# First stage reordered: three chunks of q, k and v block by block beside the layer norm, and a ring of twelve weight pieces

**Profiler page.** How to read it: one execution, slowest core, us unless ns; L and a number is a source line. 1 busy time by engine, 2 the same in 40 slices (tenths; PEclk the granted TensorE clock), 3 DMA queues, 4 the chain that set the end, 5 groups by cost and what they waited for, 6 DMA issues and landing times.

```text
span 1159.0 us, 14429 instructions; the slowest of 8 cores (1157.6 to 1159.0 us)
## 1 busy us (share of the span) xinstructions
PE 1126.4 (97%) x5376; PEld 511.8 (44%) x5376; DVE 640.0 (55%) x597; ACT 268.5 (23%) x292; POOL 86.0 (7%) x170
## 2 busy tenths in 40 slices
PE   3899999999999999999999999999999999999997
PEld 2444444444444444444444444444444444444443
DVE  5641311367646673766467557656673656355565
ACT  4543333311131113111211221122112211121111
POOL 1010000000000000000000000000000000000000
PEclk9999999999999999999999999999999999999999
DMA  9565222244333343343333334344332225554603
GB/s 238 128 138 100 38 37 37 37 82 74 55 69 59 56 81 56 55 82 60 68 55 63 65 55 80 57 73 64 55 73 37 37 37 118 90 105 76 103 38 109
DMA packets 36436, 85.17 MB, mean 73 GB/s; under 512 B 5520, under 2 KB 5648, under 8 KB 36368
## 3 DMA queue, kind: packets, MB, share of 16 engines
q0 software_dynamic: 23040, 41.95, 25.4%
q1 hardware_dynamic: 13328, 42.29, 13.7%
HBM read 117.52 MB, written 8.65 MB: 109 GB/s over the span
## 4 chain that ended last, share of the span: by engine, by line
PE 96%; DMA 3%; DVE 0%; issue 0%; POOL 0%; ACT 0%; SPq 0%; DVEq 0%; ACTq 0%; POOLq 0%
PE slot L313 81%; PE slot L271 14%; DMA ring<-w 2%; DMA xt<-x 1%; PE aux L281 1%; PE aux L263 0%; POOL ring L574 0%; DVE xnT L439 0%; DVE abuf L523 0%; DVE abuf L527 0%; SPq L211 0%; ACT vA L367 0%; ACT std L352 0%; DVE rstd L432 0%; DVE nmr L434 0%
## 5 line engine op out<-in xcount | busy, mean ns | idle before, releaser
L313 PE MATMUL slot<-xnT,ring 128*128 128x512 bf16 x4096 | 885.2, 379 | 1.0 <-ACT vA L367 1.0
L313 PEld LDWEIGHTS slot<-xnT,ring 128*128 128x128 bf16 x4096 | 400.6, 98 | 484.7 <-issue 1.9
L388 ACT ACTIVATE Cb<-slot,bt 128x1024 bf16<-128x1024 f32 x112 | 124.8, 1114 | 661.7 <-PE slot L313 661.7
L487 DVE SCALAR_TENSOR_TENSOR mask<-slot,bt,Mx 128x1024 uint16<-128x1024 f32 x112 | 143.7, 1283 | 165.7 <-PE slot L313 165.7
L500 DVE COPY_PREDICATED Fg<-mask,Cb 128x1024 bf16<-128x1024 uint16 x112 | 137.4, 1226 | 161.6 <-ACT Cb L388 161.6
L271 PE MATMUL slot<-xnT,ring 128*128 128x512 bf16 x768 | 171.4, 382 | 9.8 <-DVE xnT L439 8.1
L574 POOL DMA_DIRECT2D ring<-w x160 | 84.9, 532 | 1010.9 <-PE slot L313 813.0
L490 DVE SCALAR_TENSOR_TENSOR Mx<-slot,bt,Mx 128x1024 f32<-128x1024 f32 x112 | 143.8, 1284 | 12.8 <-DVE mask L487 1.4
L271 PEld LDWEIGHTS slot<-xnT,ring 128*128 128x128 bf16 x768 | 74.3, 98 | 101.4 <-issue 16.8
L448 DVE TENSOR_TENSOR prod<-qk 128x2048 bf16<-128x2048 bf16 x32 | 37.1, 1220 | 104.4 <-ACT qk L367 99.1
L367 ACT ACTIVATE qk<-slot,bt 128x512 bf16<-128x512 f32 x64 | 43.9, 687 | 75.1 <-PE slot L271 75.1
(11 more groups left out here) (31 smaller groups left out, 116.4 us busy)
## 6 DMA issues: line engine op xcount, KB each, us to landing
ring<-w POOLq DMA_DIRECT2D x160, 256.0 KB, 4.2
abuf<-awgt SPq DMA_DIRECT2D x64, 256.0 KB, 4.4
xt<-x SPq DMA_DIRECT2D x16, 512.0 KB, 9.9
xre<-xf SPq DMA_DIRECT2D x16, 512.0 KB, 10.3
out<-abuf SPq DMA_DIRECT2D x16, 512.0 KB, 3.7
awgt<-Aw SPq DMA_DIRECT2D x8, 32.0 KB, 1.9
bt<-btab SPq DMA_DIRECT2D x1, 80.0 KB, 9.2
```

The source lines that it names most:

```text
L313: mm = e.matmul(ps[:, q * 512:(q + 1) * 512], weight(i)[:, k, :], rows[:, k, tok:tok + 512], start=(k == 0), stop=(k == KC - 1))
L388: e.activation(dst, slot("c", h)[:], AF.Identity, bias=bt[:, col:col + 1]).then_inc(c_out, 1)
L487: e.scalar_tensor_tensor(out=mask[:, n % 2, :], in0=ps[:], scalar=bt[:, col:col + 1], in1=Mx[:, half, :], op0=ALU.add, op1=ALU.is_gt).then ...
```

**Timings so far.**

- median of 3 runs: 1159.8 us (1159.48 to 1160.04)
- profiled execution: 1160.54 us, span 1159.0 us
- TensorE (PE) busy: 1126.4 us, 97% of the span
- VectorE (DVE) busy: 640.0 us, 55%
- ScalarE (ACT) busy: 268.5 us, 23%
- chain that ended last: PE 96%, DMA 3%
- PE busy in slices 1 and 2 of 40 (29 us each): 3 tenths, 8 tenths
- DMA busy in slices 1 and 2: 9 tenths, 5 tenths
- x tile xt<-x: 16 transfers of 512 KB
- weight piece ring<-w: 160 transfers of 256 KB as written

**Computes.**

```python
xn = layernorm(x)                       # x: (4, 4096, 1024)
# attention over the FIRST axis (4 entries), 16 heads of 64; the mask of the source is zero for 4 entries
q, k, v = split(xn @ Wqkv.T + bqkv)
s = softmax(0.125 * q k^T) v @ Wproj.T + bproj
# for each output channel the component (of 8) with the largest selector logit
logits = (xn @ sel_w.T + sel_b).reshape(..., 1024, 8)
g = silu(component_output[argmax(logits)])      # components: xn @ comp_w[n].T + comp_b[n]
out = x + s * g
```

**Patch.** The ring has 12 buffers. Chunks 0 to 2, nine pieces, are computed block by block; from chunk 3 on a piece goes through all four blocks. In block 0 the first three pieces are computed in halves of 256 tokens, the first as soon as two tiles are transposed. The transposes of the next block's tiles stand behind pieces 3, 4, 5 and 6 in block 0 and behind 1, 3, 5 and 7 in blocks 1 and 2, and ScalarE normalizes a tile just ahead of evicting that piece. Loads of x tiles 4 to 11 wait for weight pieces 1 to 8, and the weight loads start when tile 1 has landed (before: tile 2). VectorE's statistics of a tile are split around the work on earlier tiles, and a tile is copied to xnT one step earlier. TensorE first runs 14 matmuls on zeros, and ScalarE loads its square-root table ahead of the data.

```diff
 SCALE = float(HD) ** -0.5
 NCOMP = 8
 NXT = 7
-NRING = 8
-NQKV = 96
+NRING = 12
+NTB = 3
+NP = 3 * NTB
+NQKV = 99
 NH = 128
 NPIECE = 24 + 2 * 64 + 8
 
...
     return g // 16, g % 16
 
 
+def first_unit(piece, part):
+
+    return part * 3 + piece if piece < 3 else 3 + piece
+
+
 def qkv_unit(c, comp, tb):
-    if c < 2:
-        return tb * 6 + c * 3 + comp
-    return 24 + (c - 2) * 12 + comp * 4 + tb
+
+    piece = c * 3 + comp
+    if c >= NTB:
+        return NP * 4 + 3 + (piece - NP) * 4 + tb
+    return NP * tb + 3 + piece if tb else first_unit(piece, 1)
+
+
+def tiles_behind(tb, piece):
+
+    if tb == 0:
+        at = (3, 4, 5, 5) if NTB == 2 else (3, 4, 5, 6)
+    else:
+        at = (1, 2, 4, 5) if NTB == 2 else (1, 3, 5, 7)
+    return [4 * tb + 4 + i for i in range(4) if at[i] == piece] if tb < 3 else []
 
 
 def build_program():
...
     eps_t = sb(es0, "eps_t", [128, 1], F32)
     bn6 = sb(es0, "bn6", [128, 2, 12], F32)
     mv = sb(es0, "mv", [128, NT, 2], F32)
-    std = sb(es0, "std", [128, NT], F32)
+    std = sb(es0, "std", [128, NT + 1], F32)
     rstd = sb(es0, "rstd", [128, NT], F32)
     nmr = sb(es0, "nmr", [128, NT], F32)
     prod = sb(es0, "prod", [128, 4, 2048], BF16)
...
         return es0.enter_context(nc.semaphore(name))
 
     const_ok = sem("const_ok")
+    warm_ok = sem("warm_ok")
     aw_out = sem("aw_out")
     ab_in = [sem("ab_in0"), sem("ab_in1")]
     bt_in = sem("bt_in")
...
             nn, rows = rows_of(t)
             if t >= NXT:
                 e.wait_ge(xn_ok, t - NXT + 1)
+            if 4 <= t < NP + 3:
+                e.wait_ge(w_in[t - 3], 16)
             e.dma_start(out=xt[:, t % NXT, :], in_=x_h[nn, rows, :]).then_inc(x_in[t % NXT], 16)
             if t == 3:
                 e.dma_start(out=bt[:], in_=bt_h).then_inc(bt_in, 16)
...
                 tr = e.transpose(bank[:, k * 128:(k + 1) * 128], xnb[:, t % 2, k * 128:(k + 1) * 128], ident[:])
             tr.then_inc(tr_pe, 1)
 
-        def qkv_matmuls(c, comp, tb):
-            u, i = qkv_unit(c, comp, tb), c * 3 + comp
+        def unit_matmuls(u, piece, tok, n):
             if u >= 6:
                 e.wait_ge(qkv_out, u - 5)
             for k in range(KC):
-                mm = e.matmul(qkv_bank(u), weight(i)[:, k, :], xnT[:, k, tb * 512:(tb + 1) * 512],
+                mm = e.matmul(qkv_bank(u)[:, 0:n], weight(piece)[:, k, :], xnT[:, k, tok:tok + n],
                               start=(k == 0), stop=(k == KC - 1))
             mm.then_inc(qkv_pe, 1)
+
+        def qkv_matmuls(c, comp, tb):
+            unit_matmuls(qkv_unit(c, comp, tb), c * 3 + comp, tb * 512, 512)
 
         def score_matmuls(j):
             c, n = j // 4, j % 4
...
             return mm
 
         e.wait_ge(const_ok, 6)
-        for t in range(4):
-            tile_transposes(t)
+        e.wait_ge(warm_ok, 1)
+        for i in range(14):
+            e.matmul(psum[2][:, 512:1024], ident[:], prod[:, 3, 0:512], start=True, stop=True)
+        tile_transposes(0)
+        tile_transposes(1)
+        e.wait_ge(tr_out, 2)
+        for piece in range(3):
+            weight_wait(piece)
+            unit_matmuls(first_unit(piece, 0), piece, 0, 256)
+        tile_transposes(2)
+        tile_transposes(3)
+        e.wait_ge(tr_out, 4)
+        for piece in range(3):
+            unit_matmuls(first_unit(piece, 1), piece, 256, 256)
         for tb in range(4):
-            e.wait_ge(tr_out, 4 * tb + 4)
-            for i in range(6):
+            if tb:
+                e.wait_ge(tr_out, 4 * tb + 4)
+            for piece in range(0 if tb else 3, NP):
                 if tb == 0:
-                    weight_wait(i)
-                qkv_matmuls(i // 3, i % 3, tb)
-                if tb < 3 and i in (1, 2, 4, 5):
-                    tile_transposes(4 * tb + 4 + (1, 2, 4, 5).index(i))
-        for c in range(2, NC):
+                    weight_wait(piece)
+                qkv_matmuls(piece // 3, piece % 3, tb)
+                for t in tiles_behind(tb, piece):
+                    tile_transposes(t)
+        for c in range(NTB, NC):
             for comp in range(3):
                 weight_wait(c * 3 + comp)
                 for tb in range(4):
                     qkv_matmuls(c, comp, tb)
-                    if (c, comp, tb) == (2, 0, 1):
-                        chunk_scores(0)
+                    if c == NTB and comp == 0 and tb in (0, 3):
+                        chunk_scores(tb // 3)
                     if (comp, tb) == (1, 2):
                         chunk_scores(c - 1)
         e.wait_ge(qkv_out, NQKV)
...
             e.activation(xnb[:, t % 2, :], xt[:, t % NXT, :], AF.Identity, scale=rstd[:, t:t + 1],
                          bias=nmr[:, t:t + 1]).then_inc(xn_ok, 1)
 
-        def qkv_evict(c, comp, tb):
-            u = qkv_unit(c, comp, tb)
+        def unit_evict(u, c, comp, tok, n):
             e.wait_ge(qkv_pe, u + 1)
             if comp < 2 and c >= 3:
                 e.wait_ge(prod_ok, (c - 2) * 4)
-            dst = vT[:, c, tb * 512:(tb + 1) * 512] if comp == 2 else qk[:, c % 3, comp, tb * 512:(tb + 1) * 512]
-            e.activation(dst, qkv_bank(u), AF.Identity, bias=bt[:, c * 3 + comp:c * 3 + comp + 1]).then_inc(qkv_out, 1)
+            dst = vT[:, c, tok:tok + n] if comp == 2 else qk[:, c % 3, comp, tok:tok + n]
+            e.activation(dst, qkv_bank(u)[:, 0:n], AF.Identity,
+                         bias=bt[:, c * 3 + comp:c * 3 + comp + 1]).then_inc(qkv_out, 1)
+
+        def qkv_evict(c, comp, tb):
+            unit_evict(qkv_unit(c, comp, tb), c, comp, tb * 512, 512)
 
         def ffn_evict(h):
             oc, w, half = half_of(h)
...
             e.activation(Fg[:, oc, half, :], Fg[:, oc, half, :], AF.Silu).then_inc(fg_ok, 1)
 
         e.wait_ge(const_ok, 6)
+        e.activation(std[:, NT:NT + 1], eps_t[:], AF.Sqrt)
         square_root(0)
         for t in range(4):
             square_root(t + 1)
             normalize(t)
         e.wait_ge(bt_in, 16)
+        for part in range(2):
+            for piece in range(3):
+                unit_evict(first_unit(piece, part), 0, piece, part * 256, 256)
+            if part == 0:
+                square_root(5)
+                normalize(4)
         for tb in range(4):
-            for i in range(6):
-                if tb < 3 and i in (0, 1, 3, 4):
-                    t = 4 * tb + 4 + (0, 1, 3, 4).index(i)
-                    if t + 1 < NT:
-                        square_root(t + 1)
-                    normalize(t)
-                qkv_evict(i // 3, i % 3, tb)
-        for c in range(2, NC):
+            for piece in range(0 if tb else 3, NP):
+                for t in tiles_behind(tb, piece):
+                    if t > 4:
+                        if t + 1 < NT:
+                            square_root(t + 1)
+                        normalize(t)
+                qkv_evict(piece // 3, piece % 3, tb)
+        for c in range(NTB, NC):
             for comp in range(3):
                 for tb in range(4):
                     qkv_evict(c, comp, tb)
...
         gate(7, 1)
 
     def vector_program(e):
-        def statistics(t):
+        def statistics(t, part):
             b = bn6[:, t % 2, :]
-            e.wait_ge(x_in[t % NXT], 16 * (t // NXT + 1))
-            if t >= 2:
-                e.wait_ge(var_ok, t - 1)
-            e.bn_stats(b[:, 0:6], xt[:, t % NXT, 0:512]).then_inc(stat_ok, 1)
-            e.bn_stats(b[:, 6:12], xt[:, t % NXT, 512:1024]).then_inc(stat_ok, 1)
-            e.wait_ge(stat_ok, 2 * t + 2)
-            e.bn_aggr(mv[:, t, :], b).then_inc(var_ok, 1)
+            if part == 0:
+                e.wait_ge(x_in[t % NXT], 16 * (t // NXT + 1))
+                if t >= 2:
+                    e.wait_ge(var_ok, t - 1)
+            e.bn_stats(b[:, part * 6:part * 6 + 6], xt[:, t % NXT, part * 512:part * 512 + 512]).then_inc(stat_ok, 1)
+            if part == 1:
+                e.wait_ge(stat_ok, 2 * t + 2)
+                e.bn_aggr(mv[:, t, :], b).then_inc(var_ok, 1)
 
         def inverse_root(t):
             e.wait_ge(std_ok, t + 1)
...
             e.tensor_tensor(out=outs[:, p % 2, :], in0=outs[:, p % 2, :], in1=xre[:, p % 8, :],
                             op=ALU.add).then_inc(out_ok, 1)
 
-        for step in range(NT + 3):
-            if step < NT:
-                statistics(step)
-            if 1 <= step <= NT:
-                inverse_root(step - 1)
-            if step >= 3:
-                tile_evict(step - 3)
+        for t in range(NT + 2):
+            if t < NT:
+                statistics(t, 0)
+            if 1 <= t <= NT:
+                inverse_root(t - 1)
+            if t >= 2:
+                tile_evict(t - 2)
+            if t < NT:
+                statistics(t, 1)
         e.wait_ge(bt_in, 16)
         for j in range(32):
             products(j)
...
     def gpsimd_program(e):
         e.memset(eps_t[:], 1e-5).then_inc(const_ok, 1)
         e.memset(ident[:], 0.0).then_inc(const_ok, 1)
```

(3 more changed lines are left out.)

**Effect.** New time over old: 1.0112, so slower.

| | before | after |
|---|---|---|
| median (4 runs each, side by side) | 1159.9 us | 1173.0 us |
| ratio, 95% interval | | 1.0112 (1.0099 to 1.0124) |
| profiled execution, its span | 1160.5, 1159.0 us | 1173.0, 1171.3 us |
| TensorE waited for normalized or copied tiles, first 100 us | 23.3 us in 8 waits, the first 11.7 | 24.9 us in 16 waits, the first 2.9 behind matmuls on zeros |
| TensorE idle, first transposes to end of block 0 | 10.3 us | 17.2 us |

The ratio leaves out executions in which the cores of one die ran longer at a lower granted clock. The forecast was 1155.2 us. The page of the kernel after: busy time, then tenths in 40 slices of 29.3 us.

The account below looks back on a forecast made before the run. TensorE was taken to bound the kernel, waiting for transfers in the first stage. The terms +1.8 - 5.2 - 6.0 + 4.8 = -4.6 us gave 1155.2 us, range 1151 to 1159.5.

Parts of the forecast that it names:

- Block 0 is bound by weights, and its ninth piece lands near 38.3 us: First stage, block 0: TensorE waits for weights; piece 8 lands near 38.3 us, 1.8 later than piece 5 did.
- The gate only lets weights through ahead of x: Loads of x: held behind block 0's nine pieces, so beside these some 9.5 to 10.5 tiles pass (19.7 us).
- Half-width units and warm-up change nothing: Start of block 0: neither changes the time, since block 0 waits for weights; no term in the sum.
- Three units more are done by then, minus 5.2 us: Block 0: when piece 8 lands, three more units of 1.74 us each are done; minus 5.2 us.
- The waits at the starts of blocks 1, 2 and 3 go, minus 6.0: Block starts: waits of 2.4, 2.4 and 1.2 us go, as the next block's last tile is transposed earlier; minus 6.0.
- The normalization one unit ahead costs 0.6 us at eight tiles, plus 4.8: Blocks 1 and 2: eviction to normalized tile, with hand-over, takes 0.6 us more than a unit, eight tiles; plus 4.8.
- Without the 4.8: Blocks 1 and 2: case that the normalization does not stall TensorE; about 1151 us.
- The strongest way to slower was piece 8 near 46 us: First stage: all twelve pieces share the queue evenly with x, piece 8 lands near 46 us; about 1163 us; slower 0.10.

**Why the prediction was wrong.**

The change made the kernel 1.12% slower (13.1 us); the forecast was 4.6 us faster. **The main cause is the new order of small steps on the three engines that hand a tile on: with it TensorE waits for normalized tiles in block 0. From its first transposes to the end of block 0 it stood idle for 17.2 us, of which 7.8 in one piece, against 10.3 us in the kernel before.** The same work also kept it busy for 27.8 us and not 24.1, since more of it ran at half rate behind waits. So block 0 ended at 56.2 us and not at 46.1, which is 10.1 of the 12.9 us by which everything behind the stage starts later. What the order cost was found by undoing it in steps, each step on top of the one before, as a ratio to the kernel before:

- With VectorE's statistics in one go again and no gate on the loads of x, the ratio fell from 1.0112 to 1.0058 (0.54%, 6.3 us). With the statistics split, the second half of tile t+1 stands behind the copy of tile t-1, and ScalarE takes the root of tile t+1 before it normalizes tile t. So a tile is normalized only when the one before it has been transposed and copied: one tile at a time, 3.9 to 4.4 us each, where a unit with its transposes takes 2.4.
- With full-width units in block 0 besides, it fell to 1.0017 (0.41%, 4.8 us). Without the gate the half-width units wait for weight pieces 0 to 2, and the transposes of tiles 2 and 3 stand behind them in TensorE's queue.
- With each tile normalized one eviction earlier besides, it fell to 0.9970 (0.47%, 5.5 us).

The three sizes belong to this order of undoing; another order may share the same 1.4% out otherwise.

The gate by itself is not settled by one number. Taken out of the change alone it gave nothing (1.0124); put alone into the kernel before, it cost 1.10%; with the statistics in one go, it was worth 0.1%, less than the intervals can tell. The gate and the order of the engines held the same tiles, and taking one away leaves the other. The gate with all three other parts undone was not measured.

Point by point:

1. *Block 0 is bound by weights, and its ninth piece lands near 38.3 us.* That block 0 waits for its weights is the step that failed, and it carried the sum. TensorE waited for no weight piece at all. The ninth, issued at 12.5 us, landed 21.2 us later, at 33.7 us and so 4.6 us earlier than the forecast, as seven tiles of x and not ten had come in beside it; still block 0 ended at 56.2 us, where the forecast meant 38.3 + 1.7 = 40.0. The sum priced the transfers and took for granted that a tile which has landed is a tile ready to use. The order in VectorE's queue was not followed from one tile to the next, though it stood in the diff; it would have shown copy, second half of the statistics, root and normalization in a ring. Where the ring was undone and the gate taken away, TensorE did wait for weights in block 0; without the gate the ninth piece landed at 42.5 us, so the gate does let weights through.
2. *The gate only lets weights through ahead of x.* It also made tile 4 late: asked for at 16.68 us, it took 9.15 us beside the ten weight pieces still under way on the same 16 DMA engines, against an own cost of about 2 us by the queue's share. The Trainium skill, page "DMA: Bandwidth & Descriptors", section "Issuing engines are not separate DMA queues", says that DMAs interleave on the same 16 DMA engines whichever engine issues them; the trace agrees, with tile 4's 9.15 us.
3. *Half-width units and warm-up change nothing.* Right for the warm-up as far as the intervals tell: without it the ratio was 1.0112 again. Wrong for the half-width units: 0.41%, measured where the gate and the split of the statistics were gone. They were taken for work that merely starts early; what mattered was what stands behind them in TensorE's queue.
4. *Three units more are done by then, minus 5.2 us.* The size of the unit, 1.73 us, was right. It counted only in the kernels with full-width units and no gate, where TensorE waited for weights in block 0: they ended it at 43.4 and 44.5 us against 46.1 for the same work before.
5. *The waits at the starts of blocks 1, 2 and 3 go, minus 6.0.* They went: TensorE's waits for copied tiles fell from 8.1 us in four to 2.0 us in two, and those two are in block 0. But the term was too large: the three waits were 1.94, 1.94 and 1.05 us, 4.9 in all. The gaps of 2.4 us held 0.45 us of transposes each, work that the change does elsewhere.
6. *The normalization one unit ahead costs 0.6 us at eight tiles, plus 4.8.* Right: 4.8 us in eight waits between 60 and 100 us. With the normalization alone moved one eviction earlier, the ratio fell by 0.46% (5.3 us) and these waits were gone. So points 5 and 6 about cancel, where the forecast had 1.2 us won by them. (Without the 4.8 the forecast's own sum gives 1150.4 us, not 1151.)
7. *The strongest way to slower was piece 8 near 46 us.* It would have cost 3.2 us (1163 us by the forecast), a quarter of the loss measured, and by weights, which were not late: piece 8 landed at 33.7 us.

Part of the loss came with the waits. Matmuls behind the 7.8 us wait ran at half rate: 32 matmuls took 7.32 us, and 4.51 us where the wait was taken away; the granted clock read 0.50 from 30 to 35 us, the 1.2 GHz level. The Trainium skill, page "TensorE: Matmul & The Clock Gate", section "Part 1: The HAM clock gate", names the throttled state as the one of an idle engine, and 426.7 against 215.7 ns from start to start for 512 columns. The trace agrees: the same eight matmuls of a unit took 3.29 us in one place of the chain of the change and 1.74 in others, 0.41 and 0.22 us each.

**What to carry to other kernels.**

Before transfers are added up, follow one item through every in-order queue it passes and ask, at each step, what stands ahead of it there and what that waits for; a ring over two engines sets a pace per item whatever the transfers do. Do not expect that undoing one suspect gives its cost back: here the gate alone cost as much in the old kernel as the whole change did, and taking it out of the new one gave nothing. And splitting an operation to start something earlier is worth checking for what it puts behind itself.

**What was not expected of the hardware.**

The granted clock read 1.00 from 22 to 28 us in the kernel before, yet its first 16 matmuls of 512 columns there took 5.74 us, 0.36 us each on average, against 0.217 at full rate (1.73 us for eight):

```profile
22.35 5.74 PE L271 MATMUL slot<-xnT,ring 128*128 128x512 bf16 x16 [3.15 <-DVE xnT L439]
```

In the change the same view read 0.50 where matmuls ran at half rate. The cause lies in the view: the trace of that core holds no record of the clock before 26.7 us, and where there is none the view prints 1.00. So a reading of 1.00 does not prove full rate; the durations of the matmuls do.
